# Moving three small pieces of work by a slot in the first two steps of a cross-attention kernel

**Profile.** How to read it: one execution, slowest core, us unless ns; L and a number is a source line. 1 busy time by engine, 2 the same in 40 slices (tenths; PEclk the granted TensorE clock), 3 DMA queues, 4 the chain that set the end, 5 groups by cost and what they waited for, 6 DMA issues and landing times.

```text
span 144.9 us, 3198 instructions; the slowest of 8 cores (143.2 to 144.9 us)
## 1 busy us (share of the span) xinstructions
PE 137.9 (95%) x1283; PEld 107.3 (74%) x1283; DVE 94.7 (65%) x176; ACT 88.6 (61%) x178; POOL 53.5 (37%) x63
## 2 busy tenths in 40 slices
PE   7998969999999899999999999999999999999982
PEld 7993747865767677787787787778777888888761
DVE  0047868499776888976785875867877744062652
ACT  4042479870396796876767867849849855740240
POOL 5912298542015051163341440630710710627110
PEclk9999999999999999999999999999999999999999
DMA  4899610056800000000000000000000000000000
GB/s 111 173 286 297 198 37 16 13 143 172 221 19 2 5 0 0 5 2 0 5 0 0 5 0 0 0 5 0 0 5 0 2 5 0 0 5 0 0 2 23
DMA packets 5693, 6.35 MB, mean 44 GB/s; under 512 B 1427, under 2 KB 5086, under 8 KB 5678
## 3 DMA queue, kind: packets, MB, share of 16 engines
q1 hardware_dynamic: 5390, 6.03, 15.3%
q10 hardware_dynamic: 288, 0.12, 0.3%
HBM read 4.69 MB, written 0.08 MB: 33 GB/s over the span
## 4 chain that ended last, share of the span: by engine, by line
PE 74%; DMA 8%; DVE 7%; SPq 4%; issue 3%; ACT 2%; DVEq 0%
PE val_ps L1043 22%; PE val_ps L1044 19%; PE val_ps L1046 18%; DMA c_rows<-in_ctx 8%; PE sc_ps L1011 4%; PE max_ps L975 3%; PE val_ps L901 2%; DVE mx L743 2%; SPq L396 2%; DVE p_lo L313 2%; PE max_ps L921 1%; ACT aug L575 1%; DVE aug L670 1%; SPq L398 1%; PE val_ps L984 1%
## 5 line engine op out<-in xcount | busy, mean ns | idle before, releaser
L1043 PE MATMUL val_ps<-aug,p_hi 128*128 128x269 f16 (+1 forms) x260 | 71.8, 279 | 0.6 <-DVE p_lo L313 0.5
L1044 PE MATMUL val_ps<-aug,p_hi 128*128 128x269 f16 (+1 forms) x260 | 71.4, 278 | 0.0
L1046 PE MATMUL val_ps<-aug,p_lo 128*128 128x269 f16 x240 | 66.7, 278 | 0.0
L595 ACT ACTIVATE p<-sc_ps 128x1024 f32<-128x1024 f32 (+1 forms) x40 | 34.8, 870 | 14.6 <-PE sc_ps L1011 14.6
L743 DVE TENSOR_REDUCE mx<-max_ps 128x2 f32<-128x1024 f32 (+2 forms) x30 | 33.9, 1131 | 14.4 <-PE max_ps L975 9.4
L597 ACT ACTIVATE p_hi<-sc_ps 128x1024 f16<-128x1024 f32 (+1 forms) x40 | 34.8, 870 | 0.0
L319 POOL COPY aug<-v_parts 128x208 f16<-128x208 f16 (+2 forms) x21 | 11.5, 549 | 59.5 <-PE val_ps L1044 59.5
L1043 PEld LDWEIGHTS val_ps<-aug,p_hi 128*128 128x128 f16 (+1 forms) x260 | 25.3, 97 | 7.9 <-issue 1.1
L1044 PEld LDWEIGHTS val_ps<-aug,p_hi 128*128 128x128 f16 (+1 forms) x260 | 25.5, 98 | 3.8
L1046 PEld LDWEIGHTS val_ps<-aug,p_lo 128*128 128x128 f16 x240 | 23.4, 98 | 4.2
L313 DVE TENSOR_TENSOR p_lo<-p,p_hi 128x1024 f16<-128x1024 f32 x20 | 24.5, 1226 | 2.4 <-ACT p_hi L597 2.1
(11 more groups left out here) (135 smaller groups left out, 134.2 us busy)
## 6 DMA issues: line engine op xcount, KB each, us to landing
c_rows<-in_ctx SPq DMA_DIRECT2D x3, 512.0 KB, 10.5
cT_raw<-in_ctxT SPq DMA_DIRECT2D x4, 208.0 KB, 4.3
k_stack<-k_hi SPq DMA_DIRECT2D x8, 103.8 KB, 2.4
image_sb<-in_image SPq DMA_DIRECT2D x1, 536.5 KB, 4.4
cT_raw<-in_ctxT SPq DMA_DIRECT2D x1, 416.0 KB, 6.7
k_stack<-k_lo SPq DMA_DIRECT2D x4, 103.8 KB, 2.4
cT_raw<-in_ctxT SPq DMA_DIRECT2D x1, 349.0 KB, 6.9
values_sb<-in_values SPq DMA_DIRECT2D x1, 228.0 KB, 7.7
```

Source lines behind the costliest of these rows:

```text
L595: nc.scalar.activation(p_32[0:n, :, s0:s0 + k, :].rearrange("p a s q -> p a (s q)"), src, ACT.Exp, bias=P_SHIFT, scale=S_SCALE)
L1043: nc.tensor.matmul(acc, hi, x_hi, start=(s == 0), stop=False)
L1044: last = nc.tensor.matmul(acc, hi, x_lo, start=False, stop=(s == NT - 1))
L1046: nc.tensor.matmul(acc, p_lo[:, par, a, s, :], x_hi, start=False, stop=False)
```

**Old kernel.**

| | before |
|---|---|
| time, median of 3 | 146.64 us (146.49 to 146.73) |
| the profiled execution: time, span of its slowest core | 146.75 us, 144.9 us |
| spans of the 8 cores | 143.2 to 144.9 us |
| TensorE matmul busy | 137.9 us (95%) |
| VectorE busy | 94.7 us (65%) |
| ScalarE busy | 88.6 us (61%) |
| GpSimd busy | 53.5 us (37%) |
| chain that ended last, by engine | PE 74%, DMA 8%, DVE 7%, SPq 4%, issue 3%, ACT 2% |
| 31.20 to 37.70 us: PE, DVE, ACT busy | 6.24, 6.23, 0.58 us of 6.50 |
| 37.70 to 44.40 us: PE, DVE, ACT busy | 6.34, 4.64, 5.79 us of 6.70 |
| 44.40 to 49.60 us: PE, DVE, ACT busy | 4.72, 4.09, 3.27 us of 5.20 |
| 49.60 to 54.10 us: PE, DVE, ACT busy | 4.50, 3.66, 4.07 us of 4.50 |

**Reference program.**

```python
scores_t = jnp.einsum('bhsd,bhtd->bhst', q, k_t) * attn_scale
probs_t = jax.nn.softmax(scores_t, axis=-1)
text_out = jnp.einsum('bhst,bhtd->bhsd', probs_t, v_t)
...
attn_scores = jnp.einsum('bhsd,bhnd->bhsn', q, k_ip) * attn_scale
qsem = jnp.einsum('bhst,bte->bhse', probs_t, text_ehs)
qsem = _l2norm(qsem)
ip_n = _l2norm(ip_ehs)
sem = jnp.einsum('bhse,bne->bhsn', qsem, ip_n)
fused = attn_scores + SEM_SCALE * sem
probs_ip = jax.nn.softmax(fused, axis=-1)
...
out = out @ W_out + b_out
out = out + residual
```

**Patch.** Three lines of `step_work` change. In step 0 the third and fourth chunks of the pair 1 maximum come after places 6 and 8 instead of 5 and 7. The fourth score unit of pair 1 and the fourth maximum chunk of pair 2 come after place 25 instead of 24. In step 1 the low part of unit 2 of pair 1 has place 4 instead of 5, so VectorE does it before it waits for the turn of pair 2, and not after `q_max`.

```diff
             if m == 0:
-                maximum(1, (0, 3, 5, 7), 13)
-                score(1, (14, 17, 20, 24), (17, 0, None, None))
-                maximum(2, (14, 17, 20, 24), None)
+                maximum(1, (0, 3, 6, 8), 13)
+                score(1, (14, 17, 20, 25), (17, 0, None, None))
+                maximum(2, (14, 17, 20, 25), None)
             elif m == 1:
-                work.extend([(5, 0, "turn", 2), (5, 1, "rows", 2), (5, 4, "lo", 1, 2), (6, 4, "lo", 1, 3)])
+                work.extend([(5, 0, "turn", 2), (5, 1, "rows", 2), (4, 4, "lo", 1, 2), (6, 4, "lo", 1, 3)])
                 score(2, (7, 11, 15, 19), (14, 0, 25, None))
                 maximum(3, (7, 11, 15, 19), 25)
```

**Effect.** New time over old: 0.9971, so close to no change.

| | before | after |
|---|---|---|
| time, median of 20 runs each | 146.65 us | 146.09 us |
| ratio, 95% interval | | 0.9971 (0.9958 to 0.9985) |
| span of the slowest core | 144.9 us (core 7) | 144.9 us (core 2) |
| from the first chunk of pair 1 to the end, median of the 8 cores | 113.16 us | 112.69 us |

Some executions of a program on all cores are slower as a whole; the ratio is worked out without these and isn't the ratio of the two medians, which would be 0.9962. The kernel is faster by 0.29% (0.15 to 0.42%), about 0.43 us (0.22 to 0.62 us).

The account below looks back on a forecast made before the run. TensorE, busy 95% of the span, was taken as the bound, held by VectorE at three waits in the first two steps. The gains, 0 + 0.25 = 0.25 us of 146.64, gave a forecast of 146.38 us, within 146.20 to 146.60 us.

Parts of the forecast that it names:

- Third and fourth chunk of pair 1 a slot later: Step 0, wait of 0.3 us before pair 1's third chunk: filling it gains 0, since VectorE ends the parts as before.
- Last chunk of pair 2 a slot later: Wait before pair 2's fourth chunk: filling it brings step 1 forward about 0.2 us, taken in by the wait at slot 8.
- Low part ahead of the turn: Step 1, wait of 0.48 us before slot 8: of 0.2 and 0.48 us together, 0.25 us is left.
- The new wait: Step 1, chunk and score behind slot 7: TensorE waits 0.4 us for `q_max`, from 47.0 to about 47.4 us.
- ScalarE as the way to a slower kernel: Step 1: pair 2's scores some 0.4 us later against TensorE's slots; if ScalarE carries this on, 146.95 us; slower 0.07.

**Why the prediction came out as it did.**

The main cause is the order of two operations on VectorE. Before the change the low part of 1.21 us stood behind `q_max`, which waits for the turn of pair 2; VectorE was idle for 0.86 us ahead of it, and TensorE then stood 0.48 us before value slot 8 of step 1, by the profile's count. With the low part put ahead of the turn alone, everything from the second chunk of pair 3 came 0.43 us earlier, of 0.46 us with all three moves, and the kernel ran at 0.997 of the time before (0.9949 to 0.9992). All three together ran at 0.9971 (0.9958 to 0.9985), about 0.43 us faster.

The forecast was 146.38 us, within 146.20 to 146.60 us. The ratio makes 146.21 us of the 146.64 us before, at the very edge of that range, and the median measured was 146.09 us. The less likely of the two main outcomes came: over 0.2% faster had a chance of 0.41, within 0.2% had 0.52. That the range held is in part luck, as the gain was foreseen at 0.25 us and the traces show 0.46 us.

**Third and fourth chunk of pair 1 a slot later: worth nothing, as TensorE waits at the turn instead.** Right but for a rest. With this move alone the turn of pair 1 and the first chunk of pair 4 came 0.04 us earlier, and the ratio was 1.0 (0.9979 to 1.002). The turn started 0.10 us behind the end of VectorE's last part of the maxima before and 0.06 us behind it after (38.31 us, part ended at 38.25 us), and 0.41 us behind the last value matmul where it had been 0.12 us: TensorE already stands there. VectorE's chain of maxima ends at the same time, so the wait of TensorE that is filled ahead of it only moves to the turn.

**Last chunk of pair 2 a slot later: brings step 1 forward by 0.2 us, but the wait at slot 8 stands behind it and takes it in.** The first half held (0.23 us, with this move alone), the second was wrong. With this move alone the wait at slot 8 stayed at 0.48 us and the gain of 0.24 us came through to the end. The wait before slot 8 hung on the low part, the low part on `q_max`, and `q_max` on the turn, which TensorE issues: when TensorE comes earlier, the whole loop does. In the whole change the gain of this move was taken in after all, but elsewhere: in the wait for `q_max` (0.24 us), once the low part stood ahead of it.

**Low part ahead of the turn: slot 8 0.25 us earlier for both moves together, and a new wait for `q_max`.** The mechanism held, the size didn't; this is the term of the sum that was mis-sized, 0.25 us against 0.46 us for everything. The low part was taken to start 0.08 us after VectorE's last part of the maxima ends; it started 0.09 us before that end (46.09 us, the part runs from 46.01 us for 0.17 us). That is 0.17 us. Another 0.04 us is the one of the first point (that part ended 14.00 us after the first chunk of pair 1 before and 13.96 us after), and the rest of the chain (low part to `q_max` to chunk to slot 8) took 48.09 - 46.09 = 2.00 us, as foreseen (45.85 to 47.85 us). So 0.25 + 0.17 + 0.04 = 0.46 us. The forecast put the chunk at 47.4 us, its insert at 0.40 us and slot 8 at 47.85 us, though these make 47.80 us; from the chunk to slot 8 0.45 us were measured. The new wait was put at 0.4 us; the chunk came 0.24 us late, and its scores another 0.12 us.

The low part (from partition 0) starts 0.09 us before the end of the part, which reads from partition 0 too. `q_max` of pair 2 (partitions 0 to 63) starts 0.08 us before the end of the low part. But the tail's low part, which reads from and writes to partition 64 on, starts 0.03 us after the end of `q_max` (47.52 against 47.49 us). The Trainium skill, page "VectorE: DVE Perf Modes", section "Two Vector instructions with no wait between them", has a model of this: an instruction is held until all earlier ones have finished if, among other cases, an input or the output begins in another group of 32 partitions than the last one read from, or written to, the same memory. The traces agree with it at these three places; no run changed the partitions alone, so that they are the cause isn't shown.

**The moves share what they can gain.** The three alone measured 0.04, 0.24 and 0.43 us at the first chunk of pair 4, 0.71 us in sum, but together 0.46 us. With the low part ahead, `q_max` follows VectorE's own chain and not the turn any more; with the turn at its old time it was just ready for the chunk, and with the turn 0.26 us earlier the chunk waited 0.24 us. With the chunk and its scores put a slot later on top of the three moves the gain was 0.75 us.

The times close. The first chunk of pair 3 with its scores took 0.88 us to slot 8 before, where the second took 0.33 us to the slot behind it, so the low part cost 0.55 us, more than the 0.48 us of the profile's count. Moved alone it left 0.46 us there: 0.13 us still lost, 0.42 of the 0.43 us measured. All three moves: 0.26 us at the turn and 0.55 us, less 0.24 us for `q_max` and 0.12 us for the late scores, make 0.45 us, and 0.46 us was measured. With the chunk and scores a slot later these two losses are gone, and slot 8 stands about 0.06 us for the end of the low part: 0.81 - 0.06 = 0.75 us.

**ScalarE as the way to a slower kernel: the scores of pair 2 reach it later, and it might carry that on.** It didn't happen. The first exponential of pair 2 started 0.11 us after slot 8 (48.20 and 48.09 us), where it had started 0.41 us ahead of it (47.69 and 48.10 us). But ScalarE had 0.43 us of idle time before the second unit's exponential, and lost only that: this one starts 0.47 us after the second chunk of pair 3 in both kernels (50.06 and 49.59 us before, 48.54 and 48.07 us on core 0 after). The distance from there to the first chunk of pair 4 stayed at 6.68 us.

**What to carry to other kernels.**

Ask of every wait on the bounding engine who drives its releaser. If it is a chain of another engine that runs on its own, filling the wait gains next to nothing (0.04 of 0.3 us here); if it hangs on the waiting engine itself, what is gained ahead of it passes through (0.24 of 0.24 us). Look for an engine that sits idle in front of an operation that waits, with ready work of which another engine is in need queued behind it, and reorder that first: one such line gave 0.43 us. Where cores reach the part in question at times that scatter by 1.6 us or more, as here, measure from a common instruction on each core; that told 0.04 us from 0.24 us where five rounds of timing couldn't tell 0.24 us from 0.46 us.

**What the runs showed of the hardware that had not been expected.**

The seam between two VectorE operations wasn't constant: -0.09 and -0.08 us between operations that begin at the same partition, +0.03 us where the next begins at partition 64. From these an estimate is that an order of the same work can differ by 0.11 to 0.12 us at one seam; no run tried it.

A score unit that is issued with its chunk started 0.12 us behind the chunk where `q_max` had ended 0.15 us ahead of it (47.64 and 47.76 us; also with the low part alone moved, where the view shows no wait), and with it where `q_max` had ended 0.3 us ahead (46.45 and 46.45 us); no run shows why. On core 7 of the kernel before, and on cores 0 and 2 of the kernel with the low part alone moved, the span from the first to the second chunk of pair 2 was 0.14 us longer than on the other cores; no run shows why either.
